# Two of the four row-tile loads move from SyncE's DMA queue to ACT's

## The chip, the cores and the metric

The kernel runs on all 8 NeuronCores of one Trainium2 chip. Each core computes 512 of the 4096 rows (2 batches of 2048) and no core talks to another. The metric is device time in microseconds of the slowest core; the times given are medians over runs.

## What is computed

The reference, cut to what matters (`x` is 2 x 2048 x 512, `ctx_512` is 2 x 154 x 256):

```python
x = x + xattn0(layernorm(x), ctx_512)   # Q = x Wq', K,V = ctx Wkv', 16 heads of 32, softmax over 154 keys, Wo'
x = x + ffn0(layernorm(x))              # square(relu(x W_fc')) W_proj', then 5 steps of a spiking neuron, mean of spikes
x = x + xattn1(layernorm(x), ctx_512)   # one head of 512, keys and values from ctx, softmax over 154 keys
x = x + ffn1(layernorm(x))              # x CB' * SCB/127 + bias
```

## The kernel before

A core's 512 rows are four tiles of 128 rows (T = 4), held in `x_rows` (128 partitions x 4 x 512, fp32). Every product is done in fp32 by three passes over a high and a low part, so each operand is split by ACT (the `_hi` cast) and DVE or POOL (the `_lo` difference). The order of work on each engine is a list written out by hand (ORDER_PE, ORDER_ACT, ORDER_DVE, ORDER_POOL); engines meet through semaphores, and each engine works strictly in the order of its list.

All DMAs are issued by SyncE (SP) in its one queue, in the order of the program. It begins with the four row tiles (L411-412, 256 KB each, one semaphore `x_loaded[t]` per tile), then the first weight slab `raw[0]` (256 KB in runs of 512 bytes), the context (154 KB), the key weights in two parts (128 and 384 KB), the second slab, the value weights (512 KB), five more slabs, and so on.

The start of the work depends on the row tiles like this. DVE takes the statistics of a tile when it has landed (`statistics`, L808, `bn_stats` L657), POOL turns the variance into 1/std (L460, L463), DVE applies it (`norm_apply`, L670), PE transposes the normalised tile (L876, part "turn" of ORDER_PE), ACT and DVE split the result (L550, L675), and the first projection (L908) and the first scores (L958) follow. DVE's list begins

```python
ORDER_DVE = [("stats", "a", 0), ("moments", "a", 0), ("stats", "a", 1), ("moments", "a", 1), ("stats", "a", 2),
    ("stats", "a", 3), ("apply", "a", 0), ("moments", "a", 2), ("apply", "a", 1), ("moments", "a", 3),
```

so the first application, and with it the first transpose, stands behind the statistics of all four tiles. PE bridges the wait with 12 matmuls on constants ("warm", L883). ACT's list begins with a one-element exponential (`load_table`, L589) that loads its function table and waits only for a memset of POOL; its next entry is the high part of the first transposed tile (L550). Later stages that the text names: the folding of the second attention's key weights (L1031).

Of the kernel before, what the change touches and what calls it, by code (L numbers as in the profile page):

```python
# [17 lines left out]
T = ROWS // P  # L18
# [197 lines left out]
def cross_attention_ffn_twice(nc, ctx, dram, out):  # L216
    def sb(name, shape, dt=F32, stack=ctx):
        return stack.enter_context(nc.sbuf_tensor(name, shape, dt))
# [4 lines left out]
    def sem(name):  # L223
        return ctx.enter_context(nc.semaphore(name))


    x_rows = sb("x_rows", [P, T, D])
# [58 lines left out]
    x_loaded = [sem(f"x_loaded{t}") for t in range(T)]  # L286
# [42 lines left out]
    x_view = dram["x"].rearrange("(t p) d -> t p d", p=P)  # L329
# [13 lines left out]
    def bank(turn):  # L343

        if turn in TURNS[2:T]:
            return psum_rows[:, TURNS.index(turn)]
        return psum_tr[:, TURNS.index(turn) % 2]

    def out_parts(t):

        return [slice(0, D)] if t < T - 1 else [slice(0, D // 2), slice(D // 2, D)]
# [12 lines left out]
    def key_groups(part):  # L364

        return range(0, 1) if part == 0 else range(1, NG)
# [32 lines left out]
    @block.sync  # L399
    def _(sp):  # L400
        def load_weight(j):

            if j >= RAW_RING:
                sp.wait_ge(w_lo_done, j - RAW_RING + 1)
            to, source = raw[:, j % RAW_RING], dram["weights"][j]
            if j < KT:
                to = to.rearrange("p (k c) -> p k c", k=KT)
                source = dram["weights"][0:KT, :, j * P:(j + 1) * P].rearrange("k p c -> p k c")
            sp.dma_start(to, source).then_inc(raw_loaded[j % RAW_RING], 16)

        for t in range(T):  # L411
            sp.dma_start(x_rows[:, t], x_view[t]).then_inc(x_loaded[t], 16)
        load_weight(0)
        sp.dma_start(ctx_sb[:], dram["ctx_t"]).then_inc(ctx_loaded, 16)
        for part in range(2):
            groups = key_groups(part)
            cols = slice(groups.start * P, groups.stop * P)
            sp.dma_start(wk0[:, :, cols], dram["wk0"][:, :, cols]).then_inc(wk0_loaded[part], 16)
        load_weight(1)
        sp.dma_start(wv0[:], dram["wv0"]).then_inc(wv0_loaded, 16)  # L420
        for j in range(2, RAW_RING):
            load_weight(j)
        for dst, name in ((bq_sb, "bq1"), (bk_sb, "bk1")):
            sp.dma_start(dst[:], dram[name]).then_inc(rows_loaded[name], 16)
        sp.dma_start(bv_rows[:], dram["bv1"].broadcast_to([P, D])).then_inc(rows_loaded["bv1"], 16)
        for j in range(RAW_RING, 2 * RAW_RING):
            load_weight(j)

        sp.wait_ge(q_filled, NG + 1)
        sp.dma_start(wk1[:], dram["wk1"]).then_inc(wk1_loaded, 16)  # L430
        sp.dma_start(wv1[:], dram["wv1"]).then_inc(wv1_loaded, 16)
        sp.dma_start(wq1[:], dram["wq1"]).then_inc(wq1_loaded, 16)
        for j in range(2 * RAW_RING, len(WEIGHTS) - KT):
            load_weight(j)

        sp.wait_ge(fc_filled, 1)
        for dst, name in ((scb_rows, "scb"), (bias_rows, "bias")):
            sp.dma_start(dst[:], dram[name].broadcast_to([P, D])).then_inc(rows_loaded[name], 16)
        for j in range(len(WEIGHTS) - KT, len(WEIGHTS)):
            load_weight(j)  # L440
        for t in range(T):
            for i, cols in enumerate(out_parts(t)):
                sp.wait_ge(out_ready[t], i + 1)
                sp.dma_start(out_view[t][:, cols], x_rows[:, t, cols]).then_inc(out_stored[t], 16)
        for t in range(T):
            sp.wait_ge(out_stored[t], 16 * len(out_parts(t)))
# [86 lines left out]
    def _(act):  # L533
# [45 lines left out]
        def probs_copy(g, b):  # L579
            turn = ("p", g, b)  # L580
            if g >= 2:
                act.wait_ge(pv_done, g - 1)
            act.wait_ge(tr_filled, TURNS.index(turn) + 1)
            nc.scalar.copy(pt[0:SIZE[b], (NB * g + b) % PT_RING], bank(turn)[0:SIZE[b]]).then_inc(pt_by_act, 1)

        def load_table():

            act.wait_ge(table_in_set, 1)
            nc.scalar.activation(table_in[:], table_in[:], ACT.Exp)  # L589
# [50 lines left out]
        def turn_p(t):  # L640
            if t >= 2:
                act.wait_ge(o1_filled, t - 1)
            turn_hi("p", t, pt1_hi[:, t % 2], lambda b: b[0:HK, 0:2 * P].rearrange("p (a c) -> p a c", a=2))

        parts = {"table": load_table, "rows_hi": lambda n, t: rows_hi((n, t), t), "w_hi": weight_hi, "keys_hi": keys_hi,
                 "first_q_hi": first_queries_hi, "q_hi": queries_hi, "v_copy": values_copy, "exp": exponents, "pt": probs_copy,
                 "o_hi": outputs_hi, "v1_hi": values1_hi, "m_hi": folded_hi, "relu": relu, "h_hi": hidden_hi,
                 "turn_c": lambda t: turn_rows("c", t), "turn_d": lambda t: turn_rows("d", t), "softmax": softmax,
# [514 lines left out]
```

## Time and profile before

| | us |
|---|---|
| median of 2 runs | 210.18 (209.83 to 210.52) |
| the profiled execution's own time | 210.84 |
| its span, slowest core (core 0) | 209.3 |
| spans of the eight cores | 205.7 to 209.3 |
| PE busy in the span | 196.6 (94%) |
| DMA queue q1 | 17.73 MB, 29.7% of 16 engines' span |

The span runs from the first to the last instruction of a core; 1.54 us of the profiled execution's time lie outside of it. Times in views are counted from the span's start. PE is a busy engine nearly throughout: what is not busy is mostly the start (the wait for the first normalised tile) and the end.

### The profile page before, as it was taken

To read this page: it belongs to the slowest core of one execution; us is meant where nothing else is said; L and a number is where in the kernel's file an instruction comes from. 1 tells how busy PE (TensorE), PEld (TensorE's weight loads), DVE (VectorE), ACT (ScalarE), POOL (GpSimd) and SP (SyncE) were. 2 spreads that over 40 slices of the span, in tenths; PEclk is the share of its full clock that TensorE was granted. 3 is DMA by queue.
4 is the path that set the end of the run, shared out by engine and by line. 5 is a ranking of instruction groups with operands and counts; after the bars stand their busy time and mean duration, and the time that the engine had idled before them with its cause. 6 is when DMAs were issued, how large, how long until landed. Compare 5 with 4: busy or idle time off the path is not lost.

```text
span 209.3 us, 3940 instructions; the slowest of 8 cores (205.7 to 209.3 us)
## 1 busy us (share of the span) xinstructions
PE 196.6 (94%) x1056; PEld 154.5 (74%) x1056; DVE 121.7 (58%) x244; ACT 93.1 (44%) x260; POOL 110.8 (53%) x133
## 2 busy tenths in 40 slices
PE   7199998999999999999999999997999999898995
PEld 7198755758566579978887888884787887777884
DVE  2646465678563279354365433127834999978652
ACT  2058878879565303476255337336442001533210
POOL 2359835755564264239786246958950047236530
PEclk9769999999999999999999999999999999999999
DMA  6898710047001330034646215751000000000023
GB/s 155 215 331 178 260 52 0 3 135 268 3 0 51 99 105 0 11 92 133 174 106 178 68 52 150 155 196 23 29 0 3 3 0 0 0 5 0 0 76 128
DMA packets 11173, 17.98 MB, mean 86 GB/s; under 512 B 1296, under 2 KB 4240, under 8 KB 11024
## 3 DMA queue, kind: packets, MB, share of 16 engines
q1 hardware_dynamic: 11152, 17.73, 29.7%
q8 instruction: 10, 0.16, 0.3%
q14 instruction: 11, 0.09, 0.1%
HBM read 16.68 MB, written 1.05 MB: 85 GB/s over the span
## 4 chain that ended last, share of the span: by engine, by line
PE 75%; issue 6%; DMA 6%; DVE 5%; POOL 4%; ACT 1%; SPq 1%; DVEq 0%; POOLq 0%; ACTq 0%
PE psum_rows L170 8%; PE psum_rows L171 8%; PE psum_rows L172 8%; PE psum_q L170 6%; PE psum_q L172 5%; PE psum_q L171 5%; PE psum_rows L958 4%; PE psum_tr L970 4%; DMA bias_rows<-bias 3%; DMA x_rows<-x 3%; PE psum_o L170 3%; PE psum_o L171 3%; PE psum_o L172 3%; DVE x_rows L802 2%; PE psum_o L983 2%
## 5 line engine op out<-in xcount | busy, mean ns | idle before, releaser
L454 POOL TENSOR_TENSOR fc_lo<-raw,fc_hi 128x512 fp32r<-128x512 f32 x16 | 22.6, 1415 | 13.2 <-ACT fc_hi L546 13.1
L454 POOL TENSOR_TENSOR pr_lo<-raw,pr_hi 128x512 fp32r<-128x512 f32 x16 | 21.1, 1332 | 14.5 <-ACT pr_hi L546 14.5
L601 ACT ACTIVATE exps<-psum_rows,minus_max 128x154 f32<-128x154 f32 x64 | 24.0, 396 | 3.6 <-DVE minus_max L727 3.6
L496 POOL TENSOR_TENSOR probs<-exps,inv_sum 128x512 f32<-128x512 f32 x16 | 16.7, 1043 | 16.8 <-DVE inv_sum L714 14.6
L170 PE MATMUL psum_rows<-pr_hi,h_hi 128*128 128x512 f32 x64 | 25.2, 394 | 0.0
L171 PE MATMUL psum_rows<-pr_lo,h_hi 128*128 128x512 f32 x64 | 25.0, 391 | 0.0
L172 PE MATMUL psum_rows<-pr_hi,h_lo 128*128 128x512 f32 x64 | 24.9, 389 | 0.0
L683 DVE TENSOR_TENSOR h_lo<-hidden_rows,h_hi 128x512 fp32r<-128x512 f32 x16 | 16.4, 1037 | 7.6 <-ACT h_hi L624 7.3
L460 POOL TENSOR_SCALAR var_eps<-mean_var 128x1 f32<-128x1 f32 x16 | 3.6, 227 | 31.3 <-DVE mean_var L662 31.1
L727 DVE TENSOR_REDUCE minus_max<-psum_rows 128x4 f32<-128x616 f32 x16 | 12.8, 798 | 11.5 <-PE psum_rows L958 11.5
L628 ACT CAST xt_hi<-psum_tr 128x512 fp32r<-128x512 f32 x8 | 4.7, 587 | 26.3 <-PE psum_tr L1071 26.3
L787 DVE SCALAR_TENSOR_TENSOR hidden_rows<-psum_q,hidden_rows 128x512 f32<-128x512 f32 x8 | 5.5, 689 | 17.2 <-ACT hidden_rows L618 17.2
L170 PE MATMUL psum_q<-xt_hi,fc_hi 128*128 128x512 f32 (+1 forms) x36 | 13.7, 381 | 1.7 <-POOL fc_lo L454 1.7
L787 DVE SCALAR_TENSOR_TENSOR hidden_rows<-psum_o,hidden_rows 128x512 f32<-128x512 f32 x8 | 5.5, 690 | 16.2 <-ACT hidden_rows L618 16.2
L802 DVE SCALAR_TENSOR_TENSOR x_rows<-psum_rows,x_rows 128x256 f32<-128x256 f32 x40 | 13.8, 412 | 1.4 <-PE psum_rows L172 1.4
L546 ACT CAST pr_hi<-raw 128x512 fp32r<-128x512 f32 x16 | 9.6, 618 | 11.0 <-PE psum_rows L172 11.0
L170 PEld LDWEIGHTS psum_rows<-pr_hi,h_hi 128*128 128x128 f32 x64 | 12.0, 188 | 2.9 <-issue 0.3
L172 PEld LDWEIGHTS psum_rows<-pr_hi,h_lo 128*128 128x128 f32 x64 | 12.0, 188 | 2.7
L171 PEld LDWEIGHTS psum_rows<-pr_lo,h_hi 128*128 128x128 f32 x64 | 12.0, 188 | 2.6
L170 PE MATMUL psum_o<-xt_hi,fc_hi 128*128 128x512 f32 (+1 forms) x36 | 13.5, 375 | 0.1
L601 ACT ACTIVATION_READ_ACCUMULATOR exps<-psum_rows,minus_max 128x1 f32 x64 | 13.6, 212 | 0.0
L172 PE MATMUL psum_q<-xt_hi,fc_lo 128*128 128x512 f32 (+1 forms) x36 | 13.3, 370 | 0.0
(183 smaller groups left out, 519.5 us busy)
## 6 DMA issues: line engine op xcount, KB each, us to landing
raw<-weights SPq DMA_DIRECT2D x44, 256.0 KB, 3.3
x_rows<-x SPq DMA_DIRECT2D x4, 256.0 KB, 4.0
wv_sb<-wv SPq DMA_DIRECT2D x2, 512.0 KB, 7.5
wq_sb<-wq SPq DMA_DIRECT2D x1, 1024.0 KB, 8.8
out<-x_rows SPq DMA_DIRECT2D x3, 256.0 KB, 2.8
wk_sb<-wk SPq DMA_DIRECT2D x1, 512.0 KB, 4.9
wk_sb<-wk SPq DMA_DIRECT2D x1, 384.0 KB, 7.5
bv_rows<-bv SPq DMA_DIRECT2D x1, 256.0 KB, 8.2
```

What stands on the lines that cost most here:

```text
L170: nc.tensor.matmul(out, stat[0], mov[0], start=start, stop=False)
L171: nc.tensor.matmul(out, stat[0], mov[1], start=False, stop=False)
L172: return nc.tensor.matmul(out, stat[1], mov[0], start=False, stop=stop)
L454: nc.gpsimd.tensor_tensor(lo, raw[:, j % RAW_RING], hi.bitcast(F32), ALU.subtract).then_inc(w_lo_done, 1)
L496: nc.gpsimd.tensor_tensor(first, tile[:, :, 0:P], scale.to_broadcast([P, GH, P]), ALU.mult)
L546: nc.scalar.copy(weight(j)[0], raw[:, j % RAW_RING]).then_inc(w_hi_done, 1)
L601: ins = nc.scalar.activation(exps[:, s % 2, h * CTX:(h + 1) * CTX], score_slot(s)[:, h // 2, (h % 2) * CTX:(h % 2 + 1) * CTX], ACT.Exp, bi ...
L683: nc.vector.tensor_tensor(to, source, hi.bitcast(F32), ALU.subtract).then_inc(done, 1)
L727: nc.vector.tensor_reduce(minus_max[:, s], score_slot(s).rearrange("p a (h c) -> p a h c", h=2), AX_X, ALU.max, negate=True).then_inc(max_ ...
L787: nc.vector.scalar_tensor_tensor(out=hidden_rows[:, f % 3], in0=psum_fc[f % 2][:], scalar=0.0, in1=hidden_rows[:, f % 3], op0=ALU.max, op1 ...
L802: nc.vector.scalar_tensor_tensor(out=x_rows[:, t, cols], in0=psum_rows[:, t, cols], scalar=thresholds[n], in1=x_rows[:, t, cols], op0=ALU. ...
L958: mm = nc.tensor.matmul(score_slot(s)[:, two], q[half, g % 2, rows], k[half, g].rearrange("p a n -> p (a n)"), start=(step == 0), stop=(st ...
```

## The change

The loop of SyncE over the four row tiles stops after two. The third and fourth tile's loads are issued by ACT, at the head of its program ahead of the first entry of its list, with the same tiles, sizes and semaphores, and so in ACT's own DMA queue. Everything that SyncE issues after the second tile moves up by two issues in its queue. No wait, buffer or computation is changed.

```diff
@@ SyncE
-        for t in range(T):
+        for t in range(2):
             sp.dma_start(x_rows[:, t], x_view[t]).then_inc(x_loaded[t], 16)
         load_weight(0)
         sp.dma_start(ctx_sb[:], dram["ctx_t"]).then_inc(ctx_loaded, 16)
@@ ACT, ahead of its list
+        for t in range(2, T):
+            nc.scalar.dma_start(x_rows[:, t], x_view[t]).then_inc(x_loaded[t], 16)
```

## Rows read from the trace of the kernel before

**Rows 1.** The page, busy time of each engine and the DMA queue.
```profile
PE 196.6 (94%) x1056; PEld 154.5 (74%) x1056; DVE 121.7 (58%) x244; ACT 93.1 (44%) x260; POOL 110.8 (53%) x133
...
q1 hardware_dynamic: 11152, 17.73, 29.7%
```

**Rows 2.** Spans and mean granted clock of three of the cores.
```profile
core 0: 209.3 us, clock 0.983
...
core 2: 205.7 us, clock 0.992
...
core 6: 208.2 us, clock 0.984
```

**Rows 3.** Chain that ended last, core 0, 0 to 20 us: start, us, what.
```profile
2.44 6.31 DMA x_rows<-x
...
9.45 0.54 DVE xn L670
```

**Rows 4.** Timeline of core 0, 0 to 12 us: start, us, engine, line, operation [idle before].
```profile
1.06 1.81 SPq L412 DMA_DIRECT2D x_rows<-x  x4
...
1.24 1.28 ACT L589 ACT_TABLE_LOAD   x1 [1.24 <-POOL table_in L466]
...
2.91 0.43 SPq L409 DMA_DIRECT2D raw<-weights  x1
...
4.45 0.69 DVE L657 BATCH_NORM_STATS2 stats<-x_rows 128x6 f32<-128x512 f32 x1 [1.10 <-DMA x_rows<-x]
...
5.34 0.69 DVE L657 BATCH_NORM_STATS2 stats<-x_rows 128x6 f32<-128x512 f32 x1
...
6.80 0.69 DVE L657 BATCH_NORM_STATS2 stats<-x_rows 128x6 f32<-128x512 f32 x1 [0.48 <-DMA x_rows<-x]
...
7.38 4.65 SPq L409 DMA_DIRECT2D raw<-weights  x5
8.84 0.69 DVE L657 BATCH_NORM_STATS2 stats<-x_rows 128x6 f32<-128x512 f32 x1 [1.34 <-DMA x_rows<-x]
...
11.30 0.58 ACT L550 CAST xt_hi<-psum_tr 128x512 fp32r<-128x512 f32 x1 [8.57 <-PE psum_tr L876]
```

**Rows 5.** Timeline of core 2, DVE alone, 3 to 10 us.
```profile
4.73 0.69 DVE L657 BATCH_NORM_STATS2 stats<-x_rows 128x6 f32<-128x512 f32 x1
...
5.63 0.69 DVE L657 BATCH_NORM_STATS2 stats<-x_rows 128x6 f32<-128x512 f32 x1
7.62 0.69 DVE L657 BATCH_NORM_STATS2 stats<-x_rows 128x6 f32<-128x512 f32 x1 [1.29 <-DMA x_rows<-x]
8.22 0.53 DVE L670 TENSOR_SCALAR xn<-x_rows,mean_var,rstd 128x512 f32<-128x512 f32 x1
```

**Rows 6.** Stretches of core 0: length, busy by engine, granted clock, DMA share, GB/s.
```profile
2.00:3.00 1.00, 1.00 (x6) 1.00 (x6) 0.28 (x3) 0.72 (x2) 0.34 (x2) 1.00 0.56 139
3.00:4.00 1.00, 1.00 (x7) 1.00 (x6) 0.19 (x4) 0.00 (x0) 0.00 (x0) 1.00 1.00 309
4.00:5.00 1.00, 1.00 (x10) 1.00 (x10) 0.56 (x1) 0.00 (x0) 0.00 (x0) 1.00 1.04 277
5.00:6.00 1.00, 0.71 (x7) 0.52 (x5) 0.90 (x3) 0.00 (x0) 0.26 (x2) 1.00 1.45 119
6.00:7.00 1.00, 0.00 (x0) 0.00 (x0) 0.42 (x3) 0.00 (x0) 0.85 (x3) 1.00 0.80 171
7.00:8.00 1.00, 0.00 (x0) 0.00 (x0) 0.49 (x1) 0.00 (x0) 0.43 (x1) 0.85 0.74 221
8.00:9.00 1.00, 0.00 (x0) 0.00 (x0) 0.16 (x1) 0.00 (x0) 0.00 (x0) 0.50 0.99 271
```

**Rows 7.** First scores and folding on core 0: ns min/median/max, first and last start.
```profile
L958 PE MATMUL psum_rows<-k_hi,q_hi x32: 296/405/410, 19.2 to 55.8; 64*128 64x308 f32 x32
...
L1031 PE MATMUL psum_q<-k_t,wq_sb x16: 292/293/297, 78.9 to 80.9; 128*128 128x154 f32 x16
```

**Rows 8.** The same two lines on core 2.
```profile
L958 PE MATMUL psum_rows<-k_hi,q_hi x32: 297/407/416, 17.5 to 54.1; 64*128 64x308 f32 x32
...
L1031 PE MATMUL psum_q<-k_t,wq_sb x16: 292/293/297, 77.3 to 79.2; 128*128 128x154 f32 x16
```

## The prediction

> **What bounds the kernel now.** I read the page first: PE is busy for 196.6 of 209.3 us and the DMA queue for 29.7% of its engines [rows 1]. So the kernel is bound by PE, and a change of loads can only matter where PE waits for data. The chain that ended last, read from its beginning, says where that is: its longest early piece is the load of a row tile, 6.31 us from its issue at 2.44 to its landing at 8.75 us, and the first application of the normalisation follows at 9.45 [rows 3]. The timeline shows why that tile decides: DVE begins the four statistics at 4.45, 5.34, 6.80 and 8.84 us, the last three are loads that land one after the other, and the application of tile 0 stands behind the fourth [rows 4]. Tiles 0 and 1 have long been there.
>
> The next question is whether a shift at 9.45 reaches the end. I compared two cores of the same execution that differ there. Core 0 applies at 9.45, core 2 at 8.22 [rows 3, 5]; their first scores start at 19.2 and 17.5, their folding matmuls at 78.9 and 77.3 [rows 7, 8]. A lead of 1.2 us has become 1.7 at the scores and is still 1.6 some 60 us later. So a shift is passed on one to one through the PE-bound part. The extra 0.4 to 0.5 us between application and scores belongs to the clock: core 0 drops to 0.50 during 7 to 8 us, after its PE has run dry [rows 6], that is the lower of the two levels, 1.2 GHz, and its mean of 0.983 stands for 2 x 0.017 x 209.3 = 7.1 us at half clock, that of core 2 (0.992) for 2 x 0.008 x 205.7 = 3.3 us [rows 2]. The other 2 us by which core 0 ends later (3.6 of span in all) arise after 79 us, where this change touches nothing.
>
> So the sum is made over one number: when DVE can apply tile 0 on the slowest core. The profiled execution took 210.84 us, 1.54 more than its span of 209.3; it is 0.66 us (0.3%) over the median of 210.18. I add the shift to the median.
>
> **The change, part by part.**
>
> *SyncE's two issues leave its queue.* Four issues take 1.81 us together, 0.45 each [rows 4]. Everything behind them (first slab, context, key weights) is issued two of these earlier: 2.91 becomes about 1.98, 0.93 us. I give this no gain by itself. From 3 to 5 us the 16 DMA engines are already occupied (share 1.00 and 1.04) by 309 and 277 GB/s [rows 6], so an earlier issue lengthens the line rather than the flow.
>
> *ACT's two issues.* ACT's first work is the table load at 1.24 us, 1.28 long, and after it ACT idles 8.57 us until 11.30 [rows 4]. The trace has no issue by ACT. The nearest rows are SyncE's: 0.45 each for the same loads, and 4.65/5 = 0.93 in the crowded stretch from 7.38 on [rows 4]. Two issues therefore cost ACT 0.9 to 1.9 us, ahead of the table load. The 8.57 us of idle time hide either; without that cover the first cast would be late by the same 0.9 to 1.9. Nobody else waits for the table.
>
> *When tiles 2 and 3 start.* With ACT free at about 1.1 us like SyncE, they are issued at about 1.1 and 1.5 instead of 1.97 and 2.44, beside tiles 0 and 1 and not behind them. This is the point of the change, and it has two faces: tiles 2 and 3 no longer stand behind 0 and 1, but 0 and 1 no longer have the DMA engines for themselves.
>
> *What DVE does then.* Its list is unchanged, and tile 1 has more behind it than tile 3. Core 2 shows the chain without waits: statistics of tile 1 at 4.73, of tile 2 at 5.63 (0.90 later, the moments of tile 1 between them), and from the statistics of tile 3 at 7.62 to the application at 8.22 it is 0.60 [rows 5]. From tile 2 to tile 3 nothing stands between, so I take 0.60 again. The application comes 0.90 + 0.60 + 0.60 = 2.10 us after the statistics of tile 1 start, but only 0.60 after those of tile 3. With 0.1 from landing to start (8.75 to 8.84), an application at 9.45 allows tile 1 to land as late as 9.45 - 2.10 - 0.10 = 7.25 us. Today it has landed by 5.34. Landing before 7.25 is a gain, after it a loss.
>
> *When tile 1 lands.* I assume equal shares for the two queues. Tiles 0 and 2 then come in together, then 1 and 3, and tile 1 lands with the last byte of the 1.05 MB. I bound that from both sides. Early end: the flow of 3 to 5 us goes on. 139 KB are in by 3.0 [rows 6]; the other 910 KB at 293 GB/s take 3.1 us: 6.1. Late end: it lands where tile 3 lands now, 8.75. What the DMA engines really moved lies between: 139 + 309 + 277 + 119 = 844 KB by 6.0, and the remaining 205 KB at 171 GB/s take 1.2 us: 7.2 [rows 6]. Tile 3 is later than that today because part of those bytes already belong to the first weight slab on engines that ran ahead. I take 7.2 plus 0.2 for the last write, 7.4, because it uses the measured flow with its hole between 5 and 7 us, of which I know no cause that the change removes. The application follows at 7.4 + 0.1 + 2.1 = 9.6 us: +0.15 against 9.45. The ends give 8.3 (-1.15) and 10.95 (+1.5).
>
> The trace of before has one queue of loads and cannot show how two share an engine. The Trainium skill (DMA: Bandwidth & Descriptors, "Queues, rings and completion order") has SP and ACT each own one ring on every one of the same 16 engines, served in turn packet by packet. By that tile 1 shares with tile 3, as assumed above.
>
> *Clock.* PE falls dry before 6 us and gets its first tile after 9.45 in either case, so I expect half clock at the start again; a shift of a microsecond can exchange a long for a short stretch, which was worth 0.4 to 0.5 us between cores 0 and 2. It goes into the range.
>
> Sum: 210.18 + 0.15 = 210.33, said as 210.3.
>
> **The rivals.**
>
> *The hole closes.* For: the flow falls from 277 to 119 GB/s at 5 us while a whole tile is outstanding [rows 6], so something other than plain bandwidth holds the one queue back, and a second queue may go on meanwhile. Against: the DMA share is 1.45 in that very stretch, so the engines sit on long packets and are not short of work. Tile 1 lands at 6.1, the application follows at 8.3, the time is 210.18 - 1.15 = 209.0; with the shorter half-clock stretch of core 2 it is 0.5 less, 208.5.
>
> *Only the issue time is saved.* Tiles 0 and 1 keep their times and tile 3 comes as much earlier as it is issued earlier: 2.44 - 1.5 = 0.94 us. Against it: with busy engines [rows 6] something must give way. The time is 209.2. The Trainium skill (same page, "Issuing engines are not separate DMA queues") states it as a rule: issuing from several engines only saves the sequencer's time. By that the sum would be 209.2 at best, and the share of 1.0 from 3 us on agrees with engines that are common to all.
>
> *Tile 1 is the new last tile (slower).* Tiles 1 and 3 end where tile 3 ends now, at 8.75, because the small-run weight slab is issued 0.93 us earlier and takes its share too. For: the slab took part of the flow ahead of tile 3 today. Against: in SyncE's queue it stands behind tile 1. DVE then has three statistics to do after 8.75 instead of one, the application comes at 10.95, the time is 210.18 + 1.5 = 211.7. It decides from a landing of tile 1 after 7.25 on; to be slower by 2% (4.2 us) it would have to land at 11.45.
>
> **How the numbers follow.** Chances: forecast 0.42 (its own range 209.6 to 211.0), hole closes 0.25, issue time alone 0.13, tile 1 late 0.20. The predicted time is 210.3. The range from 208.2 to 212.1 holds the times of all four, with 0.3 to 0.4 us more at both ends for the run-to-run width seen (209.83 to 210.52). A measurement of this kernel tells about 2% from no change, 4.2 us. No case reaches that: what is left for faster (0.03) is tile 1 undisturbed, the hole closed and a PE that never drops its clock together; for slower (0.04) a landing after 11.45 or a cost of the second queue outside the span, which no row shows. Within 2%: 0.93.
>
> **What would show it.** In the changed profile: two issues on ACT's queue at about 1.1 us and SyncE's first slab near 2.0; the table load later with ACT still idle until the first cast; the statistics of tile 1 starting at about 7.5 and those of tiles 2 and 3 behind them without idle time; the application near 9.6. If DVE waits for tile 3 as today, equal sharing is wrong; if the statistics of tile 1 start before 6.2, the hole closed; if after 8.8, the slower case holds. If the shift at the application is not found again at the first scores, the claim that it is passed on is wrong.

## The result and the profile after

| | before | after |
|---|---|---|
| time, ratio after/before with its 95% interval | 1 | 1.007 [1.0044, 1.0096] |
| median over all runs, us | 210.56 | 213.71 |
| profiled execution, us | 210.84 | 213.52 |
| its span, slowest core | 209.3 | 212.0 |

The change makes the kernel slower by 0.7%, 0.9 to 2.0 us, which is less than 2% and more than nothing. The medians are further apart than the ratio because they contain executions more than 1.5% above the fastest, which the ratio leaves out on both sides. The predicted time was 210.3; 210.2 x 1.007 is 211.7, inside the range and above the likeliest case's own range (209.6 to 211.0).

The page of the changed kernel, against [rows 1]: 0.52 MB are now in a second queue, and PE has the same share of a longer span.

```profile
span 212.0 us, 3940 instructions; the slowest of 8 cores (206.6 to 212.0 us)
...
PE 198.8 (94%) x1056; PEld 156.1 (74%) x1056; DVE 123.1 (58%) x244; ACT 93.2 (44%) x260; POOL 110.3 (52%) x133
...
q1 hardware_dynamic: 10864, 17.21, 28.7%
q10 hardware_dynamic: 288, 0.52, 1.0%
```

The timeline of the slowest core (core 5) over the first 12 us answers to [rows 4]; columns as there.

```profile
1.06 0.86 SPq L412 DMA_DIRECT2D x_rows<-x  x2
1.07 0.89 ACTq L587 DMA_DIRECT2D x_rows<-x  x2
...
1.97 0.42 SPq L409 DMA_DIRECT2D raw<-weights  x1
2.05 1.28 ACT L592 ACT_TABLE_LOAD   x1 [2.05 <-POOL table_in L466]
...
4.53 0.69 DVE L660 BATCH_NORM_STATS2 stats<-x_rows 128x6 f32<-128x512 f32 x1 [1.17 <-DMA x_rows<-x]
...
6.49 0.69 DVE L660 BATCH_NORM_STATS2 stats<-x_rows 128x6 f32<-128x512 f32 x1 [0.98 <-DMA x_rows<-x]
...
7.39 1.29 DVE L660 BATCH_NORM_STATS2 stats<-x_rows 128x6 f32<-128x512 f32 x2
...
8.59 0.53 DVE L673 TENSOR_SCALAR xn<-x_rows,mean_var,rstd 128x512 f32<-128x512 f32 x1
...
10.45 0.59 ACT L550 CAST xt_hi<-psum_tr 128x512 fp32r<-128x512 f32 x1 [6.90 <-PE psum_tr L879]
```

All four tiles are issued by 1.96 us, two in each queue, and DVE's last wait for a load is now that for tile 1 (6.49). Behind it the statistics of tiles 2 and 3 run without a wait, and the application comes 2.10 us after the statistics of tile 1. This core is not one of those that are late here. Core 6 is (the latest, core 3, applies at 10.51); DVE alone:

```profile
6.03 0.69 DVE L660 BATCH_NORM_STATS2 stats<-x_rows 128x6 f32<-128x512 f32 x1 [2.68 <-DMA x_rows<-x]
...
8.25 0.69 DVE L660 BATCH_NORM_STATS2 stats<-x_rows 128x6 f32<-128x512 f32 x1 [1.24 <-DMA x_rows<-x]
...
9.14 1.29 DVE L660 BATCH_NORM_STATS2 stats<-x_rows 128x6 f32<-128x512 f32 x2
10.35 0.53 DVE L673 TENSOR_SCALAR xn<-x_rows,mean_var,rstd 128x512 f32<-128x512 f32 x1
```

Its first scores and its folding matmuls answer to [rows 7, 8]; columns as there.

```profile
L961 PE MATMUL psum_rows<-k_hi,q_hi x32: 299/405/416, 20.0 to 57.0; 64*128 64x308 f32 x32
...
L1034 PE MATMUL psum_q<-k_t,wq_sb x16: 292/293/297, 80.2 to 82.1; 128*128 128x154 f32 x16
```

The first scores start at 20.0 us here; core 0 before had 19.2.

Why core 5, early at the start, ends last is seen in its chain between 124 and 152 us (start, us, what).

```profile
131.65 7.63 DMA bias_rows<-bias
...
139.43 1.52 POOL bias_rows L511
...
145.99 1.42 POOL fc_lo L454
147.41 0.24 issue
147.65 0.64 PE psum_q L170
```

POOL's list has the scaling of the `bias` and `scb` rows ahead of the weight splits that PE needs next. The loads of these rows are issued at 131 us, and this one lands 7.6 us later. PE runs out of weights; in the stretch from 140 to 148 us it is busy for 4.99 of 8 us on this core:

```profile
core 5: us, PE busy (x) PEld busy (x) DVE busy (x) ACT busy (x) POOL busy (x), PEclk, DMA share, GB/s
140.00:148.00 8.00, 4.99 (x21) 3.67 (x20) 6.04 (x6) 5.32 (x10) 7.42 (x6) 0.99 0.12 33
```

The same stretch shows PE busy for less than 7.9 us on five cores after the change and on three before it (worst 6.28, core 0). So there are two candidates for the loss: the start, which the change touches, and this wait, which it does not.

### The profile page after: what moved, and what is told of

Read it like the earlier page. It is cut to its first block, busy times and chain, and to the rows that moved or that the text cites. A ratio compares the mean times of both kernels' runs of the same rounds, so it can differ in the third digit from the quotient of the medians.

```text
span 212.0 us, 3940 instructions; the slowest of 8 cores (206.6 to 212.0 us)
## 1 busy us (share of the span) xinstructions
PE 198.8 (94%) x1056; PEld 156.1 (74%) x1056; DVE 123.1 (58%) x244; ACT 93.2 (44%) x260; POOL 110.3 (52%) x133
## 4 chain that ended last, share of the span: by engine, by line
PE 75%; issue 7%; DMA 6%; DVE 5%; POOL 4%; ACT 1%; SPq 1%; DVEq 0%; POOLq 0%; ACTq 0%
PE psum_rows L170 8%; PE psum_rows L172 8%; PE psum_rows L171 8%; PE psum_q L170 6%; PE psum_q L171 5%; PE psum_q L172 5%; PE psum_rows L961 4%; PE psum_tr L973 4%; DMA bias_rows<-bias 4%; PE psum_o L170 3%; PE psum_o L171 3%; PE psum_o L172 3%; DVE x_rows L805 2%; DMA x_rows<-x 2%; PE psum_o L986 2%
## 5 line engine op out<-in xcount | busy, mean ns | idle before, releaser
L454 POOL TENSOR_TENSOR pr_lo<-raw,pr_hi 128x512 fp32r<-128x512 f32 x16 | 21.6, 1359 | 14.3 <-ACT pr_hi L546 14.3
L686 DVE TENSOR_TENSOR h_lo<-hidden_rows,h_hi 128x512 fp32r<-128x512 f32 x16 | 17.9, 1132 | 9.2 <-ACT h_hi L627 9.2
L170 PE MATMUL psum_q<-xt_hi,fc_hi 128*128 128x512 f32 (+1 forms) x36 | 14.3, 398 | 3.0 <-POOL fc_lo L454 3.0
L171 PE MATMUL psum_q<-xt_lo,fc_hi 128*128 128x512 f32 (+1 forms) x36 | 14.0, 390 | 0.0
L172 PE MATMUL psum_q<-xt_hi,fc_lo 128*128 128x512 f32 (+1 forms) x36 | 13.9, 385 | 0.0
```

The lines of the kernel that those rows point to most:

```text
L170: nc.tensor.matmul(out, stat[0], mov[0], start=start, stop=False)
L171: nc.tensor.matmul(out, stat[0], mov[1], start=False, stop=False)
L172: return nc.tensor.matmul(out, stat[1], mov[0], start=False, stop=stop)
L454: nc.gpsimd.tensor_tensor(lo, raw[:, j % RAW_RING], hi.bitcast(F32), ALU.subtract).then_inc(w_lo_done, 1)
L686: nc.vector.tensor_tensor(to, source, hi.bitcast(F32), ALU.subtract).then_inc(done, 1)
```

## The experiments

Numbers over the eight cores are worked out from the timelines of all eight in the one profiled execution of each kernel: the mean, and the latest core. First scores are taken at the start of their first weight load. "Early rows" are explained below the table. Times are medians in us.

| kernel | statistics of tile 1 start, mean | first application, mean / latest | first scores, mean / latest | time |
|---|---|---|---|---|
| before | 5.23 | 8.99 / 9.49 | 18.68 / 19.70 | see above |
| after | 7.55 | 9.65 / 10.51 | 19.26 / 20.30 | see above |
| before, early rows | 5.03 | 9.06 / 9.29 | 18.77 / 19.38 | 209.18 |
| the same, again | 5.13 | 9.01 / 9.39 | 18.70 / 19.36 | 209.25 |
| after, early rows | 7.69 | 9.78 / 10.60 | 19.66 / 20.81 | 210.46 |
| ACT has tiles 1 and 3, early rows | 6.42 | 8.93 / 9.89 | 18.69 / 19.56 | 209.93 |
| ACT has tile 3 alone, early rows | 6.75 | 9.20 / 10.46 | 18.79 / 20.27 | 209.45 |
| one queue, tile 1 last, early rows | 8.42 | 10.52 / 11.05 | 20.27 / 21.24 | 210.82 |

**The wait in the middle.** The rows for `bias` and `scb` are loaded eight weight slabs earlier, on the kernel before and on the changed one.

```diff
-        for j in range(2 * RAW_RING, len(WEIGHTS) - KT):
+        for j in range(2 * RAW_RING, 32):
             load_weight(j)
         sp.wait_ge(fc_filled, 1)
         for dst, name in ((scb_rows, "scb"), (bias_rows, "bias")):
             sp.dma_start(...)
+        for j in range(32, len(WEIGHTS) - KT):
+            load_weight(j)
```

On the kernel before:

> Kernel before, with the scb and bias rows loaded eight weight slabs earlier (issue near 112 us instead of 131). Theory C (most of the measured loss is the wait of POOL for these rows, which falls differently on the cores): POOL no longer waits, PE has no gap near 144 us on any core, every core takes 99.5 us from the folding to the last stage (99.5 to 101.4 before), and the slowest core ends with the span of 79.3 + 99.5 + 29.3 = 208.1 us, 209.6 in all. Theory D (the gap has another cause): gaps near 144 us stay and the time is that of before, 210.2 to 210.6.

Measured 209.18 us (ten runs, 208.76 to 209.78), 0.9943 [0.9909, 0.9976] of the kernel before. On the changed kernel:

> The changed kernel with the scb and bias rows loaded eight slabs earlier. Theory C: no gap near 144 us; what is left against the same edit on the kernel before is the start alone, +0.6 to 0.7 us: span 80.05 + 99.5 + 29.3 = 208.9, 210.3 in all. Theory D or a cost of the second queue beyond the start: still 1.5 us or more slower than the same edit on the kernel before.

Measured 210.46 us (ten runs, 210.27 to 211.30), 1.0017 [0.9987, 1.0046] of the kernel before. The stretch from 140 to 148 us of the changed kernel with early rows, core 5:

```profile
core 5: us, PE busy (x) PEld busy (x) DVE busy (x) ACT busy (x) POOL busy (x), PEclk, DMA share, GB/s
140.00:148.00 8.00, 8.00 (x35) 6.33 (x35) 5.47 (x8) 5.59 (x11) 5.48 (x5) 1.00 0.14 36
```

All eight cores have 8.00 there in both kernels, so the gap was POOL's wait for these rows. With it gone both kernels are quicker (0.9943 and 1.0017 of the kernel before, against 1 and 1.007) and scatter far less, and what is left between them is 210.46 - 209.18 = 1.28 us (0.6%), with no overlap of the two sets of ten. That is nearly the whole 0.7%, and twice the 0.6 to 0.7 us expected, which was the shift of the mean core. It shows at the start: the latest application goes from 9.29 to 10.60, the latest first scores from 19.38 to 20.81, the slowest span from 207.7 to 209.1. In both kernels the slowest core is the one with the latest first scores (core 7, then core 1), and its mean granted clock is 0.984 both times, so the clock hardly enters the difference. DVE of core 5, which applies latest in the kernel before with early rows:

```profile
5.11 0.69 DVE L659 BATCH_NORM_STATS2 stats<-x_rows 128x6 f32<-128x512 f32 x1
...
8.68 0.69 DVE L659 BATCH_NORM_STATS2 stats<-x_rows 128x6 f32<-128x512 f32 x1 [0.71 <-DMA x_rows<-x]
9.29 0.53 DVE L672 TENSOR_SCALAR xn<-x_rows,mean_var,rstd 128x512 f32<-128x512 f32 x1
```

And of core 1, the latest one of the changed kernel with early rows:

```profile
6.09 0.69 DVE L662 BATCH_NORM_STATS2 stats<-x_rows 128x6 f32<-128x512 f32 x1 [2.73 <-DMA x_rows<-x]
...
8.50 0.69 DVE L662 BATCH_NORM_STATS2 stats<-x_rows 128x6 f32<-128x512 f32 x1 [1.43 <-DMA x_rows<-x]
...
9.39 1.29 DVE L662 BATCH_NORM_STATS2 stats<-x_rows 128x6 f32<-128x512 f32 x2
10.60 0.53 DVE L675 TENSOR_SCALAR xn<-x_rows,mean_var,rstd 128x512 f32<-128x512 f32 x1
```

**Is it tile 1?** The purest test has no second queue at all: one queue, tile 1 last.

```diff
-        for t in range(T):
+        for t in (0, 2, 3, 1):
             sp.dma_start(x_rows[:, t], x_view[t]).then_inc(x_loaded[t], 16)
```

Its base on the same chip was the kernel before with early rows, once more:

> The kernel before with early scb and bias rows once more, as the base of the other three runs on the same chip: 208.8 to 209.8 us, first application at 9.06 and first scores at 18.8 us on the mean core.

Measured 209.25 us (four runs, 209.02 to 209.32). Tile 1 last:

> The same with one queue, but SyncE issues the tiles in the order 0, 2, 3, 1, so that nothing but the arrival order changes. If it is tile 1, with three statistics behind it, that sets the first application: tile 1 lands where tile 3 lands now, its statistics start near 8.5 us, the application comes 2.10 later at 10.5 (9.06 in the base), the first scores are about 1.4 us later and the time is 210.3 to 210.8. If the loads are late as a whole and their order is of no account, the time is that of the base.

Measured 210.82 us in nine executions (210.38 to 211.06; a tenth took 232.08), 1.57 over its base and at the upper end of what was expected, with the application at 10.52 on the mean core, as expected, and the first scores 1.57 later. Core 3, DVE:

```profile
4.00 0.69 DVE L659 BATCH_NORM_STATS2 stats<-x_rows 128x6 f32<-128x512 f32 x1 [0.65 <-DMA x_rows<-x]
...
8.95 0.69 DVE L659 BATCH_NORM_STATS2 stats<-x_rows 128x6 f32<-128x512 f32 x1 [3.97 <-DMA x_rows<-x]
...
9.85 1.29 DVE L659 BATCH_NORM_STATS2 stats<-x_rows 128x6 f32<-128x512 f32 x2
11.05 0.53 DVE L672 TENSOR_SCALAR xn<-x_rows,mean_var,rstd 128x512 f32<-128x512 f32 x1
```

The same four loads in another order cost more than the second queue does. With this order of DVE, what counts is the arrival of the tile with the most DVE work behind it.

**Other splits over the two queues.** ACT issues tiles 1 and 3 and SyncE 0 and 2, without and with early rows:

```diff
-        for t in range(2):
+        for t in (0, 2):
             sp.dma_start(x_rows[:, t], x_view[t]).then_inc(x_loaded[t], 16)
...
-        for t in range(2, T):
+        for t in (1, 3):
             nc.scalar.dma_start(x_rows[:, t], x_view[t]).then_inc(x_loaded[t], 16)
```

> ACT issues the second and fourth tile, SyncE the first and third; nothing else differs from the changed kernel. Theory A (the two queues share the engines evenly, and tile 1 is the tile with most DVE work behind it): tiles 0 and 1 now land as the first pair, the statistics of tile 1 start near 5.5 us instead of 7.5 (mean of the cores after the change), tiles 2 and 3 land near 7.4, and the first application is set by tiles 2 and 3: about 7.5 + 0.6 + 0.6 = 8.7 us, mean over cores, against 9.65 after the change and 8.99 before it. Theory B (a second queue as such makes the loads late): statistics of tile 1 still after 7 us and the application near 9.6. In both, the wait of POOL for the bias rows near 135 us is untouched, so the total may scatter by some us.

> Both edits: ACT issues tiles 1 and 3, and the scb and bias rows are loaded eight slabs earlier. Theories A and C together: application near 8.7 us on the mean core, no gap near 144 us, slowest span about 208 us, 209.3 to 209.6 in all, about 0.8 us less than the changed kernel with early rows. Theory B: the same as the changed kernel with early rows.

The first, with the late rows, gave 209.63 to 215.08 us in four runs, too wide to read; its timelines show the statistics of tile 1 at 6.46 on the mean core. With early rows it is 209.93 us (0.9988 [0.9971, 1.0005] of the kernel before): 0.53 less than the change's split, but 0.75 more than one queue, and not the 209.3 to 209.6 expected. The mean application, 8.93, came close to the expected 8.7. The cores are of two kinds, which accounts for part of the rest. Core 3 goes as theory A says:

```profile
4.52 0.69 DVE L662 BATCH_NORM_STATS2 stats<-x_rows 128x6 f32<-128x512 f32 x1 [1.17 <-DMA x_rows<-x]
...
5.42 0.69 DVE L662 BATCH_NORM_STATS2 stats<-x_rows 128x6 f32<-128x512 f32 x1
...
6.76 1.29 DVE L662 BATCH_NORM_STATS2 stats<-x_rows 128x6 f32<-128x512 f32 x2 [0.36 <-DMA x_rows<-x]
```

Core 5 of the same execution has nothing before 6.89 us, then all four tiles one behind the other:

```profile
6.89 0.69 DVE L662 BATCH_NORM_STATS2 stats<-x_rows 128x6 f32<-128x512 f32 x1 [3.54 <-DMA x_rows<-x]
...
9.89 0.53 DVE L675 TENSOR_SCALAR xn<-x_rows,mean_var,rstd 128x512 f32<-128x512 f32 x1
```

Four of the eight cores are of this kind, and the slowest core sets the time: the latest application is 9.89 against 9.29 with one queue, the latest first scores 19.56 against 19.38. The profiled execution, the quickest of its ten at 209.44, is 0.25 above the one with one queue (209.19), which fits these scores; where the rest of the medians' 0.75 arises is not shown. Tile 3 alone on ACT:

```diff
-        for t in range(2):
+        for t in range(3):
             sp.dma_start(x_rows[:, t], x_view[t]).then_inc(x_loaded[t], 16)
...
-        for t in range(2, T):
+        for t in range(3, T):
             nc.scalar.dma_start(x_rows[:, t], x_view[t]).then_inc(x_loaded[t], 16)
```

> The same, but ACT issues the fourth tile alone and SyncE the first three. With equal sharing tile 3 lands with tile 0 near 5 us, tile 1 near 6.5 and tile 2 last near 7.5; the application is set by tile 1 and 2 together: 8.6 to 9.0 us, time that of the base within 0.4 us (208.8 to 209.6). If the second queue as such costs the start, the application is at 9.5 or later and the time 210 or more.

Measured 209.45 us (209.05 to 209.98), 0.2 over the base: as equal sharing had it on the mean core's application (9.20, a little over the expected 9.0), with one core at 10.46. So no split over two queues gained anything: against one queue on the same chip they cost 0.2 us (tile 3, not clear of the scatter), 0.75 (tiles 1 and 3) and 1.28 (tiles 2 and 3).

**Why the tiles are late.** In the row of stretches of the kernel before, the flow falls from 277 to 119 GB/s at 5 us [rows 6]. Is it the weight slab and the key weights queued behind the tiles? SyncE now waits for all tiles before it issues them:

```diff
+        for t in range(T):
+            sp.wait_ge(x_loaded[t], 16)
         load_weight(0)
```

On the kernel before with early rows, and on the changed one:

> Kernel before with early scb and bias rows, and SyncE waits until all four row tiles have landed before it issues the first weight slab. It asks why the loads of all cores come almost to a stop near 5 to 6 us. Theory E (the slab and key weights, in runs of 512 bytes, queued behind the row tiles cause it): without them the tiles flow on at about 300 GB/s, the statistics of tile 3 start near 6.3 us on the mean core instead of 8.46. Theory F (the stop belongs to the start of the loads themselves): tile 3 stays near 8 us. In both the weights come about 4 us later than now, so the first scores are later and the total is 2 to 4 us longer; the reading is the start of the statistics.

> The same hold on the changed kernel with early scb and bias rows: only the two pairs of row tiles are in flight. Theory E: statistics of tile 1 near 6.2 us (7.69 without the hold). Theory F: near 7.5. In both, with nothing but row tiles in the two queues, equal sharing says that DVE still finds tiles 2 and 3 landed when it has done tile 1 (statistics 0.90 and 0.61 us apart, no wait); if the second queue were served after the first, tile 1 would start near 5.2 and DVE would wait for tiles 2 and 3.

Tile 3's statistics start at 7.70 us on the mean core (8.46 without the hold), tile 1's on the changed kernel at 7.57 (7.69); the executions with and without the hold are from two chips. That is far nearer to theory F than to theory E, though the loads behind the tiles do cost tile 3 some 0.8 us with one queue; with two they cost tile 1 only 0.1. The times, 213.03 and 214.68 us, are one run each, with the weights issued late as expected. With nothing but row tiles queued, core 6 of the kernel before with the hold:

```profile
4.00:5.00 1.00, 1.00 (x7) 1.00 (x7) 0.72 (x2) 0.00 (x0) 0.00 (x0) 1.00 1.78 33
5.00:6.00 1.00, 1.00 (x9) 0.81 (x8) 0.90 (x3) 0.00 (x0) 0.53 (x2) 1.00 0.14 53
6.00:7.00 1.00, 0.01 (x1) 0.00 (x0) 0.05 (x1) 0.00 (x0) 0.85 (x3) 1.00 1.02 369
```

The flow on this core nearly stops for two microseconds with the tiles outstanding, and then it is 369 GB/s. So the fall belongs to the beginning of the loads and not to what is queued behind the tiles; what makes it is not known. With two queues it is less deep. From 4 to 6 us the flow, as a mean of the eight cores, is 159 GB/s in the kernel before and 229 in the changed one (141 and 212 with early rows, 140 and 205 with the hold). But from 2 to 4 us it is lower, 243 and 216, so that little is left of the gain.

The late cores of the changed kernel are 1, 3, 4 and 6: tile 0's statistics start at 5.9 to 6.0 us there (core 6 above), and tile 1 is latest too. That is one core of each of the pairs 0-1, 2-3, 4-5 and 6-7. In all seven profiled executions with two queues the four latest cores at tile 0 are one of each pair, not always the same one; with one queue that is so in two of seven. From 2 to 7 us the four late cores of the changed kernel move 198 to 204 GB/s and the others 234 to 257, where the kernel before has 201 to 220 on all. Why one core of a pair falls behind is not known.

**The order of DVE.** If the first application is what the start waits for, it can be taken out from behind tile 3. Tile 0 applied ahead of the statistics of tiles 2 and 3, on both kernels with early rows:

```diff
-("stats", "a", 2), ("stats", "a", 3), ("apply", "a", 0), ("moments", "a", 2), ("apply", "a", 1), ("moments", "a", 3),
+("apply", "a", 0), ("stats", "a", 2), ("apply", "a", 1), ("moments", "a", 2), ("stats", "a", 3), ("moments", "a", 3),
```

> Kernel before with early scb and bias rows, and DVE applies tile 0 ahead of the statistics of tiles 2 and 3 (and tile 1 ahead of the statistics of tile 3). If the end of the start is really set by the tile behind which the first application stands, the application of tile 0 moves from 9.06 (mean) to about 6.6 us, PE gets its first transpose near 7.2 and on many cores keeps the full clock; tile 2 and 3 follow near 10 and 11 us, and the first scores come 1 to 2 us earlier: 207.2 to 208.4 us against 209.18. If instead the weights, or the later tiles, set the first scores, less than 0.5 us is gained.

> The same order of DVE on the changed kernel with early scb and bias rows. Tile 1 lands 2.4 us later than without the change, so the application of tile 0 comes near 8.5 us (the statistics of tile 1 at 7.7 plus 0.9), 1.9 us later than on the kernel before with this order; tiles 2 and 3 are applied near 10.5 and 11. If only the first application counts, the change costs about 1.9 us here; if the last tile counts, about 0.5 us as now. Time 209.2 to 210.3 us.

On the kernel before the application came at 6.28 us on the mean core, 2.8 earlier, as expected, but the first scores only 0.37 earlier (18.40): the second of the two cases named, and far from the 1 to 2 us of the first. The time was 209.93 us (four runs, 208.61 to 210.15), 0.9895 [0.9789, 1.0001] of the kernel before on that chip. The base with early rows was not run there, so its 209.18, from another chip, is no measure for it: a gain or a loss of this order is not shown. What ended PE's waits from 5 to 21 us on core 0, its slowest:

```profile
PE psum_rows L894 <- DMA wk_sb<-wk: 2.1, 1, 2.1
PE psum_o L910 <- DVE xt_lo L677: 1.9, 1, 1.9
```

PE is through with two tiles early and then waits for the key weights and for the later tiles. The changed kernel with this order took 209.94 us (ten runs, on the same chip), with the application at 8.70 and the scores at 18.81 on the mean core. So with the first application out of the way the second queue costs nothing that these runs show, though the application is 2.4 us and the mean first scores 0.4 us later. A shift of the application reaches the scores one to one only as long as nothing else is close behind it.

Between the two lies tile 0 applied after the statistics of tile 2 and ahead of those of tile 3, on one queue with early rows:

```diff
-("stats", "a", 2), ("stats", "a", 3), ("apply", "a", 0), ("moments", "a", 2), ("apply", "a", 1), ("moments", "a", 3),
+("stats", "a", 2), ("apply", "a", 0), ("moments", "a", 2), ("apply", "a", 1), ("stats", "a", 3), ("moments", "a", 3),
```

> The base with tile 0 applied between the statistics of tile 2 and those of tile 3 (one queue). Application near 7.7 us instead of 9.06, PE idle for about 2 us instead of 3 to 4 and so less time at half clock. If the application sets the scores the time is 208.0 to 208.6; the kernel with the application still earlier gained only 0.4 us at the first scores for 2.8 us at the application, so if the later tiles or the weights set them it is 208.6 to 209.4.

Measured 208.69 us (208.44 to 208.87 in three runs, 210.58 in the fourth), 0.9889 [0.9800, 0.9978] of the kernel before and 0.56 under its base on that chip, in the second of the two expected bands. Core 0, DVE:

```profile
6.80 0.69 DVE L659 BATCH_NORM_STATS2 stats<-x_rows 128x6 f32<-128x512 f32 x1 [0.57 <-DMA x_rows<-x]
7.41 0.53 DVE L672 TENSOR_SCALAR xn<-x_rows,mean_var,rstd 128x512 f32<-128x512 f32 x1
...
8.38 0.68 DVE L659 BATCH_NORM_STATS2 stats<-x_rows 128x6 f32<-128x512 f32 x1
```

The statistics of tile 3 are hardly later for it (8.61 us on the mean core, 8.40 in the base), and the application is 1.4 us earlier (7.63 against 9.01). This is the lowest median of the study; most of its gain over the kernel before is that of the early rows (0.9894 on that chip), and whether its own 0.56 us holds is open with one of four runs 2 us above the others. The profiled execution is that one.

## Why the prediction was right, and where it was off

The direction and the mechanism held; the size was taken too small. The direction owes something to luck: it hung on +0.15 us, less than the spread of the two executions behind the 210.18, and 0.38 of the chances lay on cases that gain.

- *Where the time is set.* The start of DVE's work decides: with the wait in the middle taken out, the 1.28 us between the two kernels are those of the latest application (+1.31) and the latest first scores (+1.43). That a shift is passed on one to one holds for this loss only; when the application came 2.8 us earlier by another order of DVE, the scores gained 0.37, so that a gain is passed on one to one, as the faster rivals were priced, is not shown.
- *The issues.* SyncE's slab moved to 1.97 us (1.98 forecast). Two issues cost ACT 0.89 us (0.9 to 1.9), the table load moved from 1.24 to 2.05, and ACT still idled 6.90 us before its first cast: hidden, as said.
- *Tile 1 instead of tile 3.* DVE waits for tile 1 and then runs through; the chain from its statistics to the application is 2.10 us on core 5 (6.49 to 8.59) and on core 6 (8.25 to 10.35), the number of the forecast. Tile 1's statistics start at 7.55 us on the mean core (7.5 forecast), the application follows at 9.65 (9.6). That the means agree so closely is luck in part: the forecast was made from core 0's flow, and core 0 itself has 6.85 and applies at 8.95, half a microsecond earlier than before. Loading tile 1 last in one queue shows the cause alone.
- *The term that was mis-sized.* The forecast set this application of 9.6, made from one core's flow, against 9.45 of core 0, which was already one of the latest (mean 8.99): +0.15. Like with like, the mean moves by 0.66 us and the latest core, which sets the time, by 1.02 in the two first profiles and by 1.31 with early rows, because the cores differ more: 6.49 to 8.41 us at tile 1, against 4.73 to 5.65 before. The threshold of 7.25 was right for core 0 and was passed by five of eight cores; core 0 stayed under it and gained.
- *Clock.* The half clock at the start was there again, 0.50 from 10 to 15 us on cores 1 and 6 of the changed kernel (0.50 on core 6 before). With early rows the slowest core's mean is 0.984 in both kernels, so no stretch was exchanged there.
- *Equal sharing.* DVE found tiles 2 and 3 landed when it was done with tile 1 on all cores, as forecast. The Trainium skill (DMA: Bandwidth & Descriptors, "Issuing engines are not separate DMA queues") says that several issuing engines only save issue time. The trace nearly agrees for the flow: between 2 and 7 us it was 208 GB/s on the mean core before and 224 after. But the order of arrival changed with it, and that is what cost the time.
- *The rivals.* The hole closed only in part: between 4 and 6 us the flow rose from 159 to 229 GB/s, but it had been lower from 2 to 4 us, and tile 1's statistics started at 6.49 us at the earliest, not before 6.2. Issue time alone would have left tile 1 at 5.2 us. The slower rival's time, 211.7, is near the measured one. Its landing at 8.75 was not reached by any core, and its reason, the weight slab that takes its share, is worth 0.1 us by the hold. But the forecast was meant for the slowest core, and there the latest application, 10.51, is nearer to the rival's 10.95 than to the 9.6 of the forecast.
- *After 79 us.* The forecast left 2 us of core 0 aside as not touched by the change. Most of them are POOL's wait for the `bias` and `scb` rows, which is in both kernels: PE is busy for 6.28 of the 8 us from 140 to 148 on core 0 before, and for 8.00 on core 2. Whether the change makes it longer, as one execution of each would have it, was not settled; with early rows it is gone from both.

## What to carry to other kernels

Before two loads are put side by side in two queues, ask which of the loads that now run alone has the most work behind it: sharing brings the last one forward and the first ones back, and the consumer's own order decides which of the two counts. Set a forecast for the slowest of several cores against the spread of the cores, not against one of them. And look for waits elsewhere that scatter the time more than the change moves it: taking one out made a difference of 1.3 us readable, and itself gained 0.6%.

## What was not expected of the hardware

- The flow of a core's loads falls between 4 and 6 us, on some cores almost to nothing (33 and 53 GB/s on core 6 with the hold, 119 on core 0 before [rows 6]), while the DMA share reads 1.78 in the first of these stretches; on core 0 of the changed kernel it stays at 213 and above in steps of a microsecond.
- With two queues the cores fall into two kinds, one of each neighbouring pair in either, with tile 0's statistics near 4.4 to 4.9 us on four and near 6 us on the other four; in the kernel before all were between 3.6 and 4.5.
- A load that spreads a 2 KB row over 128 partitions, behind weight slabs in the same queue, took up to 7.6 us from issue to landing in the changed kernel (8.5 in one with early rows), more than PE's supply of split weights lasted.
